# Context and quantised x as bytes inside zeroed 16-bit words

### Which function is being tuned?

```python
def fake_quant(x, scale, zp):
    q = clip(round(x / scale + zp), 0, 255)
    return (q - zp) * scale

def xattn(x1, x2):                      # x1 = layernorm(x), x2 = context
    return matmul(fake_quant(x1, s1, z1), fake_quant(x2, s2, z2))

def ffn(x):
    base = x @ W_base.T + b_base
    weights = sparsemax(x @ W_router.T + b_router)          # 8 experts
    h = einsum('bsd,edr->bser', x, lora_A)                  # rank 16
    return base + einsum('bser,bse,ero->bso', h, weights, lora_B)

x = x + tanh(g_xattn) * xattn(layernorm(x), ctx)
return x + tanh(g_ffn) * ffn(layernorm(x))
```

### What was edited?

The context is rounded straight into the low byte of each 16-bit word of `ctxq`, which was cleared before; the words are read as float16, so a value n stands for n x 2^-24, and the constant that scales the product takes the factor back. x is quantised in the same way into `q_16`, transposed so, read out of PSUM as uint16 and copied out minus 128. The byte buffers and the conversions of the context go. GpSimd clears the buffers. ScalarE's pass over quantised x remains for the row sums, behind the copy out of PSUM. Both half sums of the last batch are formed by VectorE as uint16.

```diff
+STEP16 = 2.0 ** -24
...
-        ctx_u8 = sb("ctx_u8", [P, U_SLOTS, D], UINT8)
+        sums = sb("sums", [P, 2, D], UINT16)
         ctxq = sb("ctxq", [P, B, KC, D], FP16)
-        q_u8 = sb("q_u8", [P, 2, D], UINT8)
+        spent = sb("spent", [P, D], UINT8)
...
+        q_low = q_16[:, :, :].bitcast(UINT8).rearrange("p i (n two) -> p i n two", two=2)
+        ctx_low = ctxq[:, :, :, :].bitcast(UINT8).rearrange("p b k (n two) -> p b k n two", two=2)
...
-                eng.tensor_tensor(total, ctxq[:, 1, first, :] if k == 1 else total, ctxq[:, 1, first + k, :],
-                                  ALU.add).then_inc(chunks_added[half], 1)
+                eng.tensor_tensor(total, ctxq[:, 1, first, :].bitcast(UINT16) if k == 1 else total,
+                                  ctxq[:, 1, first + k, :].bitcast(UINT16), ALU.add).then_inc(chunks_added[half], 1)
...
+            def zero_ctx(b, k):
+                pool.memset(ctxq[:, b, k, :].bitcast(UINT32), 0).then_inc(ctx_zeroed, 1)
+            for i in range(2):
+                pool.memset(q_16[:, i, :].bitcast(UINT32), 0).then_inc(q_zeroed, 1)
+            for k in range(KC):
+                zero_ctx(0, k)
...
-                if i >= U_SLOTS:
-                    pool.wait_ge(ctx_ready, i - U_SLOTS + 1)
-                pool.tensor_scalar(ctx_u8[:, i % U_SLOTS, :], ring_part(i), INV2, Z2, ALU.mult, ALU.add)\
+                ctx_is_zeroed(pool, i)
+                pool.tensor_scalar(ctx_low[:, b, k, :, 0], ring_part(i), INV2, Z2, ALU.mult, ALU.add)\
...
-            def ctx_to_16(b, k):
-                ctx_is_rounded(pool, b * KC + k)
-                pool.tensor_scalar(ctxq[:, b, k, :], ctx_u8[:, (b * KC + k) % U_SLOTS, :], 1.0, -MID, ALU.mult, ALU.add)\
-                    .then_inc(ctx_ready, 1)
...
-            ctx_to_16(0, 0)
-            ctx_to_16(0, 1)
             round_ctx(0, 2)
-            for k in range(2, 6):
-                ctx_to_16(0, k)
+            for k in range(4):
+                zero_ctx(1, k)
             q_scales(2)
             q_scales(3)
-            ctx_to_16(0, 6)
-            ctx_to_16(0, 7)
             q_scales(4)
             quantise(4)
-            ctx_to_16(1, 0)
             q_scales(5)
             quantise(5)
-            for k in range(1, 4):
-                ctx_to_16(1, k)
+            for k in range(4, KC):
+                zero_ctx(1, k)
             q_scales(6)
             quantise(6)
             q_scales(7)
-            ctx_to_16(1, 4)
-            ctx_to_16(1, 5)
             rsqrt2(0, 0)
-            ctx_to_16(1, 6)
-            ctx_to_16(1, 7)
...
-            add_half()
...
-            def q_to_16(t):
+            def sum_rows(t):
                 tile_is_rounded(act, t)
-                if t >= 2:
-                    act.wait_ge(q_turned, t - 1)
-                act.activation(q_16[:, t % 2, :], q_u8[:, t % 2, :], ACT.Copy,
-                               accum_out=rowsum[:, t:t + 1]).then_inc(q16_ready, 1)
+                if t >= 1:
+                    act.wait_ge(q_summed, t)
+                act.activation(spent[:, :], q_16[:, t % 2, :].bitcast(UINT16), ACT.Copy,
+                               accum_out=rowsum[:, t:t + 1]).then_inc(q_summed, 1)
...
-                act.activation(qT[:, t % Q_SLOTS, :, :], qbank[t % 2][:, :, :], ACT.Copy, bias=-MID)\
+                act.activation(qT[:, t % Q_SLOTS, :, :], qbank[t % 2][:, :, :].bitcast(UINT16), ACT.Copy, bias=-MID)\
...
             def add_half():
-                dve.wait_ge(ctx_ready, B * KC)
-                dve.wait_ge(q16_ready, TILES)
-                add_chunks(dve, 1)
+                all_rounded(dve)
+                for half in range(2):
+                    add_chunks(dve, half)
...
             def turn_q(t):
-                pe.wait_ge(q16_ready, t + 1)
+                tile_is_rounded(pe, t)
...
-                pe.wait_ge(ctx_ready, t // TPB * KC + k + 1)
+                ctx_is_rounded(pe, t // TPB * KC + k)
```

More of the change, by code:

```diff
@@ L22 @@
 UINT8 = mybir.dt.uint8
+UINT16 = mybir.dt.uint16
+UINT32 = mybir.dt.uint32
 INT32 = mybir.dt.int32
@@ L31 @@
 MID = 128.0
+TOP = 255.0
+STEP16 = 2.0 ** -24
 N_SCALARS = 6
 RING = 5
-U_SLOTS = 4
 Q_SLOTS = 3
@@ L116, in flamingo_layer @@
         hw = late[:, 3 * D:3 * D + ER]
-        ctx_sum = [u8[:, 0:2, :].rearrange("p i d -> p (i d)").bitcast(FP16) for u8 in (ctx_u8, q_u8)]
+        q_low = q_16[:, :, :].bitcast(UINT8).rearrange("p i (n two) -> p i n two", two=2)
+        ctx_low = ctxq[:, :, :, :].bitcast(UINT8).rearrange("p b k (n two) -> p b k n two", two=2)
         ident16 = sb("ident16", [P, P], FP16)
@@ L150, in flamingo_layer @@
         b_router = sc[:, N_SCALARS:N_SCALARS + E]
-        INV1, INV2, ZS1, C, D1, D2, CD1, CD2, NKZ1, SS = (cc[:, i:i + 1] for i in range(10))
+        INV1, INV2, ZS1, C, D1, D2, CD1, CD2, NKZ1, SS, C0 = (cc[:, i:i + 1] for i in range(11))
         TX, TF = th[:, 0:1], th[:, 1:2]
@@ L177, in flamingo_layer @@
                        "G": sem("ctx_rounded_g")}
-        ctx_ready = sem("ctx_ready")
+        ctx_zeroed = sem("ctx_zeroed")
         q_rounded = {"V": sem("q_rounded_v"), "G": sem("q_rounded_g")}
-        q16_ready = sem("q16_ready")
+        q_zeroed = sem("q_zeroed")
+        q_summed = sem("q_summed")
         q_turned = sem("q_turned")
@@ L184, in flamingo_layer @@
         added = sem("added")
-        chunks_added = [sem("chunks_added_g"), sem("chunks_added_v")]
+        chunks_added = [sem("chunks_added_0"), sem("chunks_added_1")]
         colsum_done = sem("colsum_done")
@@ L231, in add_chunks @@
         def add_chunks(eng, half):
-            first, total = half * KC // 2, ctx_sum[half]
-            assert KC // 2 * MID <= 2048 and B == 2
+            first, total = half * KC // 2, sums[:, half, :]
+            assert KC // 2 * TOP <= 1024 and B == 2
             for k in range(1, KC // 2):
@@ L259, in ctx_is_rounded, with ctx_is_zeroed, all_rounded @@
             eng.wait_ge(ctx_rounded[ROUND_BY[i]], ROUND_BY[:i + 1].count(ROUND_BY[i]))
+        def ctx_is_zeroed(eng, i):
+            eng.wait_ge(ctx_zeroed, i + 1)
+        def all_rounded(eng):
+            for by in "VSG":
+                eng.wait_ge(ctx_rounded[by], ROUND_BY.count(by))
         def ring_part(i):
@@ L369, in quantise @@
                 if t >= 2:
-                    pool.wait_ge(q16_ready, t - 1)
-                pool.tensor_scalar(q_u8[:, t % 2, :], xs[:, t, :], qm[:, t % 2:t % 2 + 1], qa[:, t % 2:t % 2 + 1],
+                    pool.wait_ge(q_turned, t - 1)
+                    pool.wait_ge(q_summed, t - 1)
+                pool.tensor_scalar(q_low[:, t % 2, :, 0], xs[:, t, :], qm[:, t % 2:t % 2 + 1], qa[:, t % 2:t % 2 + 1],
                                    ALU.add, ALU.mult).then_inc(q_rounded["G"], 1)
-            def ctx_to_16(b, k):
-                ctx_is_rounded(pool, b * KC + k)
-                pool.tensor_scalar(ctxq[:, b, k, :], ctx_u8[:, (b * KC + k) % U_SLOTS, :], 1.0, -MID, ALU.mult, ALU.add)\
-                    .then_inc(ctx_ready, 1)
             def rsqrt2(t, i):
@@ L385, in rsqrt2 @@
                     .then_inc(rs2_ready, 1)
-            def add_half():
-                pool.wait_ge(ctx_ready, B * KC)
-                add_chunks(pool, 0)
             def add_bias(t):
@@ L482, in round_ctx @@
                 ring_ready(act, i)
-                if i >= U_SLOTS:
-                    act.wait_ge(ctx_ready, i - U_SLOTS + 1)
-                act.activation(ctx_u8[:, i % U_SLOTS, :], ring_part(i), ACT.Identity, bias=Z2, scale=INV2)\
+                ctx_is_zeroed(act, i)
+                act.activation(ctx_low[:, b, k, :, 0], ring_part(i), ACT.Identity, bias=Z2, scale=INV2)\
                    .then_inc(ctx_rounded["S"], 1)
@@ L508, in _ @@
             round_ctx(0, 1)
-            q_to_16(0)
-            q_to_16(1)
             q_out(0)
             q_out(1)
+            sum_rows(0)
+            sum_rows(1)
             round_ctx(0, 3)
             round_ctx(0, 6)
-            q_to_16(2)
             round_ctx(0, 7)
+            q_out(2)
+            sum_rows(2)
             round_ctx(1, 0)
-            q_to_16(3)
-            q_out(2)
+            q_out(3)
+            sum_rows(3)
             col_out(0)
-            q_out(3)
             round_ctx(1, 1)
-            q_to_16(4)
             q_out(4)
+            sum_rows(4)
             round_ctx(1, 3)
-            q_to_16(5)
             round_ctx(1, 4)
+            q_out(5)
+            sum_rows(5)
             round_ctx(1, 5)
-            q_out(5)
             round_ctx(1, 6)
             round_ctx(1, 7)
-            q_to_16(6)
-            q_to_16(7)
+            q_out(6)
+            sum_rows(6)
+            sum_rows(7)
             high_part(0)
             high_part(1)
-            q_out(6)
             for k in range(2, 5):
@@ L579, in _ @@
             dve.tensor_scalar(D1, Z1, -1.0, MID, ALU.mult, ALU.add)
-            dve.tensor_scalar(D2, Z2, -1.0, MID, ALU.mult, ALU.add)
```

(24 more changed lines are left out.)

### Where does the old version spend its time?

How to read it: one execution, slowest core, us unless ns; L and a number is a source line. 1 busy time by engine, 2 the same in 40 slices (tenths; PEclk the granted TensorE clock), 3 DMA queues, 4 the chain that set the end, 5 groups by cost and what they waited for, 6 DMA issues and landing times.

```text
span 195.4 us, 2691 instructions
## 1 busy us (share of the span) xinstructions
PE 163.7 (84%) x932; PEld 140.6 (72%) x932; DVE 117.7 (60%) x223; ACT 54.1 (28%) x78; POOL 91.1 (47%) x107
## 2 busy tenths in 40 slices
PE   0037999945639964999999999999999999999993
PEld 0023455412414963999799999999999999999992
DVE  3767169977697899949862572581591492341221
ACT  3077298995933502200400110020020020020000
POOL 2497888989999595997051033024014014000000
PEclk9999999999999997899999999999999999999999
DMA  5999996766048640020011011011011002011011
GB/s 143 379 407 404 399 398 262 263 185 238 0 130 235 176 156 0 0 94 16 0 65 42 3 67 42 0 65 42 0 65 42 0 31 80 0 65 42 3 65 42
DMA packets 9610, 22.72 MB, mean 116 GB/s; under 512 B 1024, under 2 KB 5120, under 8 KB 9600
## 3 DMA queue, kind: packets, MB, share of 16 engines
q1 hardware_dynamic: 9600, 22.59, 32.5%
HBM read 18.39 MB, written 4.19 MB: 116 GB/s over the span
## 4 chain that ended last, share of the span: by engine, by line
PE 60%; POOL 17%; DVE 14%; issue 3%; DMA 3%; ACT 2%; SPq 1%; POOLq 0%
PE acc L850 45%; POOL ctxq L377 7%; PE acc L858 6%; PE acc L785 4%; PE xbank L837 3%; DMA xs<-in_x 3%; POOL rs L347 2%; DVE w_lo L655 2%; DVE cum L677 2%; POOL q_u L371 2%; DVE ctxq L648 2%; POOL qm L352 1%; DVE q_u L239 1%; DVE stats L594 1%; POOL qa L350 1%
## 5 line engine op out<-in xcount | busy, mean ns | idle before, releaser
L850 PE MATMUL acc<-w_hi,xT_lo 128*128 128x400 f32 (+1 forms) x192 | 66.8, 348 | 0.0
L850 PE MATMUL acc<-w_hi,xT_hi 128*128 128x400 f32 (+1 forms) x192 | 65.5, 341 | 0.0
L850 PE MATMUL acc<-w_lo,xT_hi 128*128 128x400 f32 (+1 forms) x192 | 65.4, 340 | 0.0
L785 PE MATMUL acc<-ctxq,qT 128*128 128x512 f16 x128 | 31.4, 389 | 9.3 <-POOL ctxq L377 3.3
L850 PEld LDWEIGHTS acc<-w_hi,xT_lo 128*128 128x128 f32 x192 | 36.4, 189 | 0.4
L850 PEld LDWEIGHTS acc<-w_lo,xT_hi 128*128 128x128 f32 x192 | 36.4, 189 | 0.0
L850 PEld LDWEIGHTS acc<-w_hi,xT_hi 128*128 128x128 f32 x192 | 36.3, 189 | 0.0
L785 PEld LDWEIGHTS acc<-ctxq,qT 128*128 128x128 f16 x128 | 12.0, 100 | 25.4 <-issue 5.3
L505 ACT ACTIVATE hwT_hi<-acc 128x128 fp32r<-128x128 f32 x8 | 2.2, 278 | 91.3 <-PE acc L920 91.3
L397 POOL TENSOR_TENSOR xs<-xs,ctxq 128x1024 f32 (+1 forms) x8 | 19.8, 2469 | 14.7 <-DVE ctxq L648 12.3
L702 DVE SCALAR_TENSOR_TENSOR xs<-acc,th,xs 128x400 f32<-128x400 f32 (+3 forms) x24 | 13.0, 568 | 19.4 <-PE acc L858 19.2
(11 more groups left out here) (77 smaller groups left out, 215.1 us busy)
## 6 DMA issues: line engine op xcount, KB each, us to landing
ring<-in_ctx SPq DMA_DIRECT2D x16, 512.0 KB, 6.4
xs<-in_x SPq DMA_DIRECT2D x7, 512.0 KB, 5.8
ring<-in_weights SPq DMA_DIRECT2D x8, 400.0 KB, 3.2
out_y<-xs SPq DMA_DIRECT2D x8, 312.0 KB, 2.2
out_y<-xs SPq DMA_DIRECT2D x8, 200.0 KB, 1.9
ring<-in_weights SPq DMA_DIRECT2D x4, 360.0 KB, 3.8
xs<-in_x SPq DMA_DIRECT2D x2, 256.0 KB, 3.5
ctxq<-in_b_base SPq DMA_DIRECT2D x1, 512.0 KB, 5.5
```

Source lines behind the costliest of these rows:

```text
L785: return pe.matmul(acc[t % 2][n][:, :], qT[:, t % Q_SLOTS, k, :], ctxq[:, t // TPB, k, n * HALF:(n + 1) * HALF], start=(k == 0), stop=(k = ...
L850: ins = pe.matmul(acc[i][g][:, 0:CUTS[g + 1] - CUTS[g]], l, r[:, k, cols], start=(k == 0 and a == 0), stop=(k == KC - 1 and a == 2))
```

### What were the times without the change?

| | us |
|---|---|
| measured, median of three | 197.74 |
| span of the profiled execution | 195.4 |
| TensorE busy | 163.7 |
| VectorE busy | 117.7 |
| GpSimd busy | 91.1 |
| ScalarE busy | 54.1 |

### What was predicted before the run?

Up to about 64 us an engine-hopping chain was taken to bind, GpSimd being slow in its first stage; 9.0 - 0.9 - 2.1 - 2 + 3 = 7.0 us saved from 197.74 us gave 190.7 us, range 186.5 to 196.5 us.

### Did it help?

The edit saved 2.9% of the run time.

The kernel with the change takes 192.04 us (median of four runs, 191.74 to 192.96) where the kernel before, run beside it, took 198.04 us (196.84 to 199.34). The ratio is 0.971, with a 95% interval from 0.966 to 0.976. Medians and ranges are over all runs of a kernel, ratios and intervals over those within 1.5% of its fastest. The profiled execution has a span of 190.0 us, where it was 195.4 us.

A forecast was written before the change was run, and what follows sets the result against it.

The forecast's parts named there:

- What bounds: Up to about 64 us, a chain hopping between engines binds, GpSimd slow in the first stage; then the dense layer fills TensorE.
- The wait of 9.0 us: First stage: from ScalarE's last context rounding, 42.96 us, to GpSimd's last conversion, 51.96 us; counted as 9.0 us won.
- 2 us off for the scales and moments: Scales of x and moments keep their own chain between GpSimd and VectorE, so 2 us of the gain is taken off.
- 3 us for earlier quantising and earlier transfers: Second quarter of x quantised earlier and transfers into the ring released earlier, counted as 3 us won.
- The clearings: Eighteen on GpSimd, 0.54 us each; ten ahead of the first scale lose 0.9 us, eight fall into time conversions leave.
- The additions: Three more on VectorE ahead of the second tile's routing, 0.70 us each: 2.1 us lost if none hides.
- The way to the other side: Writing every second byte slows VectorE's roundings and 16-bit additions to 1.5 and 1.9 us; kernel 199 us; chance of slower 0.08.

### Why was the prediction right?

The forecast of 190.7 us, 3.6% less, in a range of 186.5 to 196.5 us, held: 192.04 us, 3.0% less than the 198.04 us beside it. The main cause of the measured outcome is that sixteen conversions of context bytes to 16 bits, 18.5 us, left GpSimd's program, where they stood between the small steps (scales of x, reciprocal roots) that set when VectorE can normalise and when TensorE's attention tile 6 (of 0 to 7) can start. That tile started at 51.19 us instead of 57.36 us, and with eight conversions that nobody reads put back into the changed kernel it started at 56.24 us and the kernel took 198.83 us, where 198.16 us was measured for the kernel before. That the sum came near is in part luck: its first term, the wait, was about 4 us too large, and of the 3.0 us that it set off for clearings and additions at most 1.5 us was found. Taken point by point:

- *What bounds.* The forecast said that up to about 64 us a chain that hops between engines sets the time, with GpSimd as its slow hop, and that TensorE is full behind it. This held in the main: of 6.17 us won at attention tile 6, 5.4 us were left at the end of the span.
- *The wait of 9.0 us.* It was taken as the time from ScalarE's last rounding (42.96 us) to GpSimd's last conversion (51.96 us), with TensorE waiting for the converted words. The kind of wait was wrong. The kernel with unread conversions has TensorE waiting for the rounding alone, and gains nothing. What waited behind the last conversion was the reciprocal root of tile 1, at 52.19 us. At that place 4.93 us of conversions were removed, which is what the term should have been, and 2.5 us won.
- *2 us off for the scales and moments.* Right in kind and near in size: once the conversions are gone, GpSimd stands 2.42 us for VectorE's moments of tile 1 ahead of the last root.
- *3 us for earlier quantising and earlier transfers.* Conversions further up gave 3.7 us, by which the scales of tile 7, the last, ended earlier; with four unread conversions put back ahead of them, 2.5 us of it were gone. The part put down to transfers fell: the last context transfer was issued at 32.5 us instead of 33.4 us, but at 32.2 us with the unread conversions, where nothing was won. With eight byte slots instead of four the kernel before took 198.06 us, and its transfers came no earlier.
- *The clearings.* Estimated at 0.54 us each and 0.9 us lost at the first scale. They took 0.47 us each (eight in 3.76 us), and the first scale started at 6.65 us instead of 6.38 us, 0.3 us. The forecast placed the eight later ones in free time, but four of them, 1.86 us, came to lie in the chain at 33.55 us. The moments of tile 6 were there at 34.9 us and its scales started at 35.49 us, so they cost at most 0.6 us.
- *The additions.* 2.1 us was the bound, 0.6 us the price. Six additions took 4.1 us, but three had taken 3.3 us before, since the first of them, beside GpSimd's own, took 1.91 us and takes 0.69 us now. With three of them back on GpSimd the stretch from attention tile 6 to the transpose in the layer's second tile was 36.78 us, where it was 36.84 us before and 37.44 us with the change.
- *The way to the other side.* That writing every second byte slows the rounding did not happen: VectorE quantised a tile in 0.77 to 0.82 us, as it had when no conversion ran beside it (0.76 and 0.81 us). With the x part alone, where GpSimd converts beside it, the same strided bytes took 1.53 us, as the packed ones had. So the worst case named there comes from GpSimd's work and not from the stride. Further, ScalarE rounded a part in 1237 ns instead of 1232 ns, and an addition of 16-bit integers took 0.70 us, as the float16 one had.

The x part of the change was not priced by itself. Alone, with the context as before, it made the kernel 1.6% slower (200.57 us). On top of the context part the runs do not settle what it gives: 193.15 us without it and 192.04 us with it, in ranges that overlap, and tile 6 started 0.8 us earlier with it, counted from the second tile's moments, where two traces of one program differed by 0.7 us. Its harm alone is put down to ScalarE's new order, in which the next context part was rounded 3.2 us later (0.9 us of that from later first transfers); this is read from the trace, and no run tried it apart.

The Trainium skill bears on two of these. In "VectorE: DVE Perf Modes", section "What auto-detection actually checks", the Trainium skill says that an operation with one source may run two elements per cycle if source and destination are in SBUF and their outermost dimensions are even or equal; it asks for packed neighbours only in the 16-bit mode. The trace agrees in that 1024 float32 elements went out as every second byte in 0.77 to 0.82 us, no slower than as packed bytes (0.76 and 0.81 us). In "SBUF — State Buffer", section "Who interferes with whom", the Trainium skill says that VectorE and GpSimd share a pair of ports, that a VectorE instruction with two inputs in SBUF contends with a GpSimd instruction that reads SBUF, as does one in a two-port mode, and that whoever comes first there holds the pair for the whole instruction. The trace agrees again: beside GpSimd the quantising took 1.53 us instead of 0.82 us, and the addition 1.91 us instead of 0.69 us.

### What carries over to other kernels?

An engine that does a bulk conversion between small steps of another chain delays that chain by up to the bulk's time (here 18.5 us of it cost about 6 us), even if nobody waits for the converted data; so look at what stands behind the bulk work in the same program, not only at who reads its result. Where a conversion only widens, the narrow value can be written straight into the wide word, cleared ahead of time in the engine's idle start. When such work leaves, price its removal up to the next wait that ends last, here VectorE's moments 2.4 us behind, and count buffer slots that come free as a gain only if more slots alone make the old kernel faster. Before two traces are compared by a start time, look when the first data landed in each: here that differed by up to 1.9 us.

### What did the runs show of the hardware?

- TensorE multiplied float16 words with only the low byte set (n x 2^-24) at the same 389 ns mean per 128x512 matmul as ordinary values.
- Small operations of VectorE with two inputs were stretched until GpSimd's running two-input operation ended. In the kernel after, timelines of GpSimd (two lines) and of VectorE (two lines):

```profile
62.82 2.69 POOL L416 TENSOR_TENSOR w_lo<-ring,w_hi 128x800 fp32r<-128x800 f32 x1
65.47 2.34 POOL L410 TENSOR_TENSOR xs<-xs,ctxq 128x1024 f32<-128x1024 f32 x1
```

```profile
64.03 1.51 DVE L682 TENSOR_TENSOR_SCAN cum<-ones_e,lg_sorted 128x8 f32<-128x8 f32 x1
65.58 2.25 DVE L684 TENSOR_TENSOR cand<-cum,inv_k 128x8 f32<-128x8 f32 x1
```

  The running sum over eight numbers ends at 65.54 us, GpSimd's subtraction at 65.51 us; the product behind it ends at 67.83 us, GpSimd's addition at 67.81 us. With GpSimd idle, in the layer's third tile, the same two take 0.17 us each.
- GpSimd cleared 128x512 32-bit words in 0.47 us, and one of 128x128 in 0.20 us.
